# One row maximum over two neighbouring PSUM banks instead of one per bank, in a transformer layer kernel

### What does this kernel compute?

```python
def attn(x):                      # 16 heads of 16, window of 64 tokens
    q = rmsnorm(proj(wq_w, wq_b), qn_w)
    k = rmsnorm(proj(wk_w, wk_b), kn_w)
    v = proj(wv_w, wv_b)
    allowed = (i[None, :] <= i[:, None]) & (i[:, None] - i[None, :] < WINDOW)
    scores = einsum('bhqd,bhkd->bhqk', q, k) * HEAD_DIM ** -0.5
    attn = softmax(where(allowed, scores, -inf))
    return einsum('bhqk,bhkd->bhqd', attn, v) @ wo_w.T + wo_b
def ffn(x):                       # x_prev: x one token earlier
    xr = mu_r * x + (1.0 - mu_r) * x_prev
    xk = mu_k * x + (1.0 - mu_k) * x_prev
    return sigmoid(xr @ W_r) * (square(relu(xk @ W_k)) @ W_v)
x = x + attn(layernorm(x))
x = x + ffn(layernorm(x))
```

### What was edited?

`bank_s` and `bank_o` become one tensor of two banks each, with the two banks as views of it. VectorE takes the maximum of a pair of neighbouring banks (2 x 4 heads x 128 keys) with one instruction, when both are written, and raises its semaphore by 2. The second and third q and k products, with the clip and the sum of squares that go with them, move from banks 4 and 10 to banks 5 and 11. TensorE's waits keep their counts.

```diff
--- before.py
+++ after.py
@@ -158,8 +158,10 @@
 
         bank_t = [ps(f"bank_t{i}") for i in range(2)]
         bank_p = [ps(f"bank_p{i}") for i in range(2)]
-        bank_s = [ps(f"bank_s{i}") for i in range(2)]
-        bank_o = [ps(f"bank_o{i}") for i in range(2)]
+        pair_s = ctx.enter_context(nc.psum_tensor("bank_s", [P, 2, 512], FP32))
+        pair_o = ctx.enter_context(nc.psum_tensor("bank_o", [P, 2, 512], FP32))
+        bank_s = [pair_s[:, i, :] for i in range(2)]
+        bank_o = [pair_o[:, i, :] for i in range(2)]
         bank_a = bank_s + bank_o
 
 
@@ -199,7 +201,7 @@
         STACK_LOADS = 16 * 2 * len(Q_SLOTS)
 
 
-        QK_AT, V_AT = (4, 10), (7, 13)
+        QK_AT, V_AT = (5, 11), (7, 13)
 
         SPLIT_AT = (1, 4, 7, 10)
 
@@ -677,14 +679,15 @@
             def maximum(s, n):
 
                 t, c = n // 4, n % 4
-                dve.wait_ge(a_done, s.after(BANKS, n + 1))
+                dve.wait_ge(a_done, s.after(BANKS, n + 2))
                 if n == 0:
 
                     if past(count := s.after(1, 0)):
                         dve.wait_ge(maxT_done, count)
-                nc.vector.tensor_reduce(smax[:, t, 4 * c:4 * c + 4],
-                                        bank_a[n % 4][:, :].rearrange("p (h k) -> p h k", h=4),
-                                        AX.X, ALU.max).then_inc(max_ready, 1)
+                pair = (pair_s, pair_o)[c // 2]
+                nc.vector.tensor_reduce(smax[:, t, 4 * c:4 * c + 8],
+                                        pair[:, :, :].rearrange("p b (h k) -> p (b h) k", h=4),
+                                        AX.X, ALU.max).then_inc(max_ready, 2)
 
             def attended(s, t):
 
@@ -806,8 +809,8 @@
                     clip(f, 0)
 
                 for n in range(BANKS):
-                    if attend:
-                        maximum(s, n)
+                    if attend and n % 2 == 1:
+                        maximum(s, n - 1)
                     if front and n in QK_AT:
                         sum_squares(f, QK_AT.index(n))
                         clip(f, QK_AT.index(n) + 1)
```

### What did one profiled run look like?

The page is one execution under the profiler, slowest core; times in us unless marked ns, Lnnn a source line. Parts: engine busy times, 40 slices in busy tenths (PEclk is TensorE's granted clock), DMA queues, the critical chain, the costliest instruction groups (busy, mean ns, idle before and its releaser), DMA issues. The chain is left out here.

```text
span 1796.8 us, 58969 instructions
## 1 busy us (share of the span) xinstructions
PE 1668.0 (93%) x22405; PEld 1226.1 (68%) x22405; DVE 1345.0 (75%) x2969; ACT 1170.1 (65%) x2209; POOL 923.0 (51%) x828
## 2 busy tenths in 40 slices
PE   1689999999999999999999999999999999999985
PEld 1457677777777767777777776777777777677664
DVE  3767888777788877788877778887777888777652
ACT  0457766667776666676666677666667766666743
POOL 5335555455555545555544555554555555455333
PEclk9789999999999999999999999999999999999988
DMA  2332223443223333322334332233433223432220
GB/s 64 95 97 67 77 77 107 107 108 85 76 81 85 108 107 97 89 78 75 96 108 108 96 81 78 79 101 107 108 85 81 80 80 108 107 106 75 58 65 24
DMA packets 265072, 157.70 MB, mean 88 GB/s; under 512 B 16034, under 2 KB 264611, under 8 KB 264868
## 3 DMA queue, kind: packets, MB, share of 16 engines
q1 hardware_dynamic: 264868, 154.47, 31.9%
HBM read 35.40 MB, written 16.78 MB: 29 GB/s over the span
## 5 line engine op out<-in xcount | busy, mean ns | idle before, releaser
L577 ACT ACTIVATE prob<-bank_s 128x512 f32<-128x512 f32 x512 | 304.9, 595 | 124.1 <-PE bank_s L989 120.5
L410 POOL TENSOR_TENSOR parts<-rest,parts 128x512 bf16<-128x512 f32 x128 | 150.0, 1172 | 315.5 <-ACT parts L517 315.5
L989 PEld LDWEIGHTS bank_s<-q_st,k_st 99*128 99x128 bf16 (+1 forms) x4096 | 188.6, 100 | 80.4 <-issue 27.5
L989 PE MATMUL bank_s<-q_st,k_st 99*128 99x64 bf16 (+1 forms) x4096 | 207.4, 194 | 0.0
L983 PE MATMUL bank_s<-mask_b,ident_b 128*128 128x512 bf16 x512 | 199.6, 390 | 4.3 <-DMA q_st<-neg_p 4.3
L446 ACT ACTIVATE v_own<-bank_p 128x256 f32<-128x256 f32 x128 | 48.3, 377 | 222.2 <-PE bank_p L907 221.4
L400 POOL TENSOR_SCALAR x_in<-x_in,mv,rstd 128x256 f32<-128x256 f32 x128 | 189.9, 1491 | 5.8 <-POOL rstd L392 5.8
L457 ACT ACTIVATE sq<-qk 128x512 f32<-128x512 f32 x128 | 151.2, 1181 | 52.0 <-DVE qk L664 52.0
L685 DVE TENSOR_REDUCE smax<-bank_o 128x4 f32<-128x512 f32 x256 | 166.8, 683 | 4.4 <-PE bank_o L967 4.4
L685 DVE TENSOR_REDUCE smax<-bank_s 128x4 f32<-128x512 f32 x256 | 166.4, 680 | 4.6 <-PE bank_s L967 4.6
L355 POOL TENSOR_TENSOR gate<-gate,rest 128x512 f32<-128x512 f32 x64 | 80.0, 1269 | 149.4 <-ACT rest L484 149.4
(11 more groups left out here) (132 smaller groups left out, 4416.3 us busy)
## 6 DMA issues: line engine op xcount, KB each, us to landing
q_st<-parts SPq DMA_DIRECT2D x384, 128.0 KB, 2.5
k_st<-parts SPq DMA_DIRECT2D x384, 128.0 KB, 2.5
x_in<-x SPq DMA_DIRECT2D x32, 512.0 KB, 4.0
x<-x SPq DMA_DIRECT2D x32, 512.0 KB, 3.8
out<-x SPq DMA_DIRECT2D x32, 512.0 KB, 3.0
q_st<-neg_p SPq DMA_DIRECT2D x96, 16.0 KB, 2.1
xT<-wqkT SPq DMA_DIRECT2D x1, 512.0 KB
w_v<-wvT SPq DMA_DIRECT2D x1, 256.0 KB
```

The costliest lines, as they stand in the source:

```text
L410: nc.gpsimd.tensor_tensor(parts[:, 2, :, P * t:P * t + P], rest[t % 2][:, :, :], parts[:, 1, :, P * t:P * t + P], ALU.subtract)\
L577: nc.scalar.activation(prob[n % 3][:, :, :].rearrange("p h q -> p (h q)"), bank_s[n % 2][:, :], ACT.Exp).then_inc(prob_ready, 1)
L989: last = nc.tensor.matmul(dst[P - (hi - lo):P, WINDOW * j:WINDOW * j + WINDOW], k[0:ROWS, h, lo:hi], q[0:ROWS, h, WINDOW * i:hi], start=Fa ...
```

### What were the times without the change?

| what | value |
|---|---|
| time, median of 3 runs | 1796.91 us (1796.06 to 1797.23) |
| the profiled execution | 1798.65 us, span 1796.8 us |
| TensorE matmul busy | 1668.0 us, 93% |
| VectorE busy | 1345.0 us, 75% |
| ScalarE busy | 1170.1 us, 65% |
| GpSimd busy | 923.0 us, 51% |
| granted TensorE clock, mean | 0.982 |

### Faster or slower?

Run time stayed within half a per cent, up by 0.14%.

The kernel after takes 1799.93 us (median of 20 runs, 1796.49 to 1802.17) against 1796.91 us for the one before (20 runs, 1792.89 to 1798.43): ratio 1.0014, 95% interval 1.0008 to 1.0020. By that ratio it is 2.5 us longer, by the two medians 3.0 us; both lie inside the 0.2% that was called no change. Of the 20 executions after, nine had a mean granted TensorE clock of 0.985 and a median of 1797.32 us, and eleven one of 0.981 to 0.983 and a median of 1800.94 us; the profiled one, 1797.32 us with a span of 1795.5 us, is among the nine, so the traces must be compared stretch by stretch, not by their spans.

A forecast was written before the change was run, and what follows sets the result against it. TensorE was taken to set the pace, with VectorE's saving off the path and counted zero. 1796.9 us plus 1 to 2 us of added waiting gave 1798.3 us, range 1792 to 1804.

The forecast's parts named there:

- 1 to 2 us of added waiting: At the fifth score bank: 0.03 us a sequence, 1 us in 32, perhaps 2 with a short refill.
- its class: Whole kernel: no change that matters, within 0.2%, chance 0.59; against 0.17 faster and 0.24 slower.
- TensorE sets the pace and the maxima are off its path: Where the change acts: TensorE's steady wait, 49.2 us before the transposes, ends with VectorE's normalisation; saved maximum time counts zero.
- A pair would take about 1.21 us and save 0.06 us of VectorE: VectorE's maxima: 1.21 us against 1.27 us for two, saving 0.5 us a sequence, 15 us in 32, off the path.
- The fifth score bank would wait for its pair and cost 0.03 us a pass, 1 us in all: Fifth bank's mask load: released at 926.91 instead of loading at 926.88, 0.03 us a sequence, 1 us in 32.
- The rival that TensorE would stand for half a pair in every pass, 19 us: Score banks: slack not real, TensorE waits 0.59 us x 32 = 19 us, giving 1815.8 us; chance of any slower time 0.24.

### Why was the prediction right on the time and wrong on the reason?

The prediction said: no change that matters, 1798.3 us, made of 1 to 2 us of added waiting. Measured are 2.5 us more, 0.14%, so its class holds. The sum held by luck: the waiting that it counted does not lengthen a pass, and another loss of like size was not in it.

- **TensorE sets the pace and the maxima are off its path: right.** The pass period is 52.78 us in the loop before and after, and TensorE's steady wait for the normalised input is 49.2 us before and 49.1 us after.
- **A pair would take about 1.21 us and save 0.06 us of VectorE: right.** It takes 1.22 us. Two maxima in a row started 1.20 us apart for the two; a pair with its banks ready starts 1.14 us after the one before it. The busy time of VectorE falls by 13.6 us and none of it shortens a pass.
- **The fifth score bank would wait for its pair and cost 0.03 us a pass, 1 us in all: right in the delay, wrong in the cost.** Its mask came 0.02 us later, counted from the transposes before it, and 0.05 us after the pair ended, but the pass was no longer for that: 52.78 us before and after. This is the step that failed: a delay ahead of a bank was added up over 32 passes, though it did not reach the period.
- **The rival that TensorE would stand for half a pair in every pass, 19 us: did not come.**
- **What was missing: code behind the loop.** The prediction counted instructions by their time alone. The pairs made a turn of the loop, which is two passes, 18 VectorE instructions shorter (337 to 319), and in the passes behind the loop VectorE halts while instructions are loaded, at a fixed place in the text of the program (the 703rd VectorE instruction, with one turn of the loop counted, in all seven traces that show it), so that it fell on other work.

The main cause of the longer time, as far as the runs show it, is that this halt came to stand where TensorE waits for VectorE. It lies in the last pass but one, which is straight-line code: VectorE stands still for 1.4 to 3.0 us with no semaphore to wait for. Before the change that was 2.28 us at the 43rd instruction behind the loop, in the inverse root mean square of the next sequence, with 0.8 us on TensorE's path (TensorE came to its first product with v 10.54 us behind the transposes of the maxima, and after the change 9.74 us). After it, it was 3.04 us at the 62nd, between the normalised attention output and its turning, and TensorE waits for just that: from the transposes of the maxima to the next feed-forward product 30.12 us against 28.27 us, 1.85 us more, at full clock. In a kernel with the pairs but with the q and k products left at banks 4 and 10 the same halt was followed by 6.8 us in which TensorE's granted clock was 1.2 GHz, and the stretch took 32.48 us; with pairs in the loop alone it was 3.4 us at that clock, and 31.00 us.

The test was to put the 18 instructions back, as nine memsets in each pass of the loop that compute nothing, with all pairs in place. The halt moved back to the 44th instruction, the stretch took 27.47 us, and the time was 0.9984 of before (0.9975 to 0.9993), 0.30% below the ratio of the change alone. With pairs in the loop alone the halt moved to the 61st instruction, in code that had not been touched. With pairs in the passes outside the loop alone, the last two or the first two, it stayed at the 43rd or 44th, and the time was 0.9995 of before.

The 2.5 us do not add up from the traces, each of which is one execution. After the change the pass with the halt is 1.90 us longer than before (52.08 against 50.18 us), but the pass ahead of it is 1.97 us shorter and the end 1.58 us shorter; in each of these two the granted clock fell to 1.2 GHz for 3.4 us before the change and not after it. The traced execution after has one of the nine higher mean clocks (0.985, median 1797.32 us); of the eleven lower ones (0.981 to 0.983, median 1800.94 us) no trace was kept, so that the clock fell behind the halt in them, as in these two kernels, is not shown.

The Trainium skill, "Runtime: NRT & Kernel Launch", section "Instruction fetch mechanics", says that an engine's instruction memory is refilled in blocks while it runs, that crossing a block is mostly hidden, and that a taken branch out of the loaded window causes a fetch stall. The trace agrees that instructions are loaded around the halt and that the loop needs none from 300 to 1650 us on the instruction queue whose packets come at the halt. That the halt is the crossing of such a block would fit its fixed place in the program, but no run shows a block's edge; if it is one, it was not hidden here: VectorE stood 2.28 us before the change and 3.04 us after it.

What stays open: why the halt lies at that instruction, and what the rest of the time follows. The shorter stretch accounts for 0.8 us of the 2.6 us by which the median of the kernel with the memsets beats before. In the traces another 1.57 us lie behind the last transposes of the maxima, where the granted clock fell for 3.4 us before the change and did not with the memsets; why was not isolated. Two runs do not follow the halt in their time: with pairs in the loop alone the halt stood in the output chain and the stretch took 31.00 us, but the ratio was 1.0003 (0.9994 to 1.0012); with single maxima behind one wait for two in the loop, no halt showed and the stretch took 27.53 us, but the ratio was 0.9998 (0.9989 to 1.0008) and not the 0.9984 of the memsets. Differences of about 0.001, nearly as large as the one to be explained, thus have no shown cause.

### What carries over to other kernels?

When an edit changes how many instructions an engine has, in a loop or ahead of it, look in the trace at the first straight-line code behind the loop for idle time that ends with "issue", and at what waits for the instruction that comes next: here the cost of a halt depended on where it fell, 0.8 us in one place and 2.65 us in the other. A loss of some microseconds that no pass of the loop shows, and that follows instruction count and not the operation that was changed, can be tested with a few instructions that do nothing, put where the engine waits anyway. VectorE was off the critical path: 13.6 us less of its work shortened no pass, and yet its halt reached the path through the one result that TensorE waits for. Before such a difference is put down to one stop, compare several executions, since the traces of single ones differed by 1.6 to 2.0 us in stretches that the change did not aim at.

### What was not expected of the hardware?

- VectorE's halt behind the loop: 1.38 to 3.04 us with two instruction packets of 0.02 MB in all, in seven of the eight traces, always at the 703rd VectorE instruction of the program's text, one turn of the loop counted; in the eighth that is the instruction behind a wait of 1.96 us, and no halt is to be seen.
- TensorE has a stop of its own behind the loop, 2.56 to 3.11 us in all eight traces, after which the granted clock was 1.2 GHz for 3.4 to 6.8 us in six of them.
- One stop of VectorE can cost more than its length: against the stretch with the memsets, 27.47 us, a halt of 3.04 us cost 2.65 us at full clock and 5.0 us where TensorE's granted clock then fell to 1.2 GHz for 6.8 us.
- Fewer operations are not as many instructions fewer: with 256 maxima less, VectorE has 225 semaphore instructions more in the whole program, since a single maximum carried its wait and a pair mostly needs an instruction for it.
